# Which granule opens chunk 2: the order of layer 0 and layer 1 in a three-layer interaction network

### Which function is being tuned?

```python
def _cin(x, Ws, bs):                       # x: 512 samples, 32 fields, 32 dims
    h = x
    for i, (W, b) in enumerate(zip(Ws, bs)):   # W0: 128 x (32*32), W1: 128 x (64*32), W2: 1 x (64*32)
        O, H = W.shape[0], h.shape[1]
        z = jnp.einsum('bhd,bmd,ohm->bod', h, x, W.reshape(O, H, F))
        z = jax.nn.relu(z + b[None, :, None])
        if i < n_layers - 1:
            half = O // 2
            h, direct = (z[:, :half, :], z[:, half:, :])
        else:
            direct = z
        directs.append(direct)
    return jnp.sum(jnp.concatenate(directs, axis=1), axis=-1)
```

### What does the change do?

Chunk 2 too takes its granules in the order 1, 0, 2, 3, 4, on every engine. ACT no longer copies the fields of chunk 3 in chunk 1; it does so in chunk 2, behind the high parts of granule 1 and ahead of that of granule 0. The copy for chunk 4 stays where it is in chunk 2. The dropped condition `if i < last` was always true in chunk 1.

```diff
+LATE_LAYER0 = (1, 2)
@@ cin_kernel
     def order(i):
 
-        return (1, 0, 2, 3, 4) if i == 1 else tuple(range(i == last, GRANULES))
+        return (1, 0, 2, 3, 4) if i in LATE_LAYER0 else tuple(range(i == last, GRANULES))
@@ vector, even chunks
-                    if 0 < i < last:
+                    if 0 < i < last and i not in LATE_LAYER0:
                         layer0(i)
                     layer1(i, 1)
                     layer1_d(i, 1)
+                    if i in LATE_LAYER0:
+                        layer0(i)
                     layer1(i, 2)
@@ scalar, chunk 1
                     make_hi(i, 2)
                     make_hi_d(i, 2)
-                    if i + 2 <= last:
-                        copy_fields(i + 2)
                     make_hi(i, 3)
                     make_hi_d(i, 3)
-                    if i < last:
-                        leave_hidden0(i + 1)
+                    leave_hidden0(i + 1)
                     make_hi(i, 4)
@@ scalar, even chunks
                     leave_direct0(i)
-                    if 0 < i < last:
+                    if 0 < i < last and i not in LATE_LAYER0:
                         make_hi(i, 0)
                     make_hi(i, 1)
                     make_hi_d(i, 1)
+                    if i in LATE_LAYER0:
+                        copy_fields(i + 1)
+                        make_hi(i, 0)
                     make_hi(i, 2)
```

### Where does the old version spend its time?

The page is one execution under the profiler, slowest core; times in us unless marked ns, Lnnn a source line. Parts: engine busy times, 40 slices in busy tenths (PEclk is TensorE's granted clock), DMA queues, the critical chain, the costliest instruction groups (busy, mean ns, idle before and its releaser), DMA issues.

```text
span 508.8 us, 6043 instructions
## 1 busy us (share of the span) xinstructions
PE 499.6 (98%) x1982; PEld 362.2 (71%) x1982; DVE 477.1 (94%) x440; ACT 395.8 (78%) x477; POOL 480.0 (94%) x167
## 2 busy tenths in 40 slices
PE   8999999999999999999999999999999999999996
PEld 6456777777777777777777777777777777777774
DVE  3889999999999999999999999999999999999882
ACT  0768887969778797887969788796987879788861
POOL 0698999999999999999999999999999999999992
PEclk9999999999999999999999999999999999999998
DMA  8998898798898978898788889879889898897600
GB/s 307 416 378 324 339 339 318 277 324 319 288 354 287 325 303 302 331 323 334 287 323 290 300 336 346 310 264 321 325 289 351 304 316 303 310 329 289 232 15 22
DMA packets 23646, 153.32 MB, mean 301 GB/s; under 512 B 2688, under 2 KB 4864, under 8 KB 7488
## 3 DMA queue, kind: packets, MB, share of 16 engines
q1 hardware_dynamic: 23616, 152.94, 81.7%
HBM read 152.67 MB, written 0.26 MB: 301 GB/s over the span
## 4 chain that ended last, share of the span: by engine, by line
PE 89%; DMA 6%; ACT 1%; POOL 1%; SPq 1%; DVE 1%; issue 0%; DVEq 0%; ACTq 0%
PE acc L289 20%; PE acc L306 18%; PE acc L294 18%; PE acc L295 17%; PE acc L300 4%; PE acc L299 4%; PE acc L302 4%; DMA xo<-in_x_other 3%; PE u L343 3%; DMA xn<-in_x_near 2%; POOL lo L586 1%; PE acc L368 1%; ACT hi L596 1%; DVE prod L410 0%; SPq L228 0%
## 5 line engine op out<-in xcount | busy, mean ns | idle before, releaser
L586 POOL TENSOR_TENSOR lo<-prod,hi 128x1536 fp32r<-128x1536 f32 (+2 forms) x158 | 474.0, 3114 | 3.2 <-ACT hi L596 3.2
L596 ACT ACTIVATE hi<-prod 128x1536 fp32r<-128x1536 f32 (+2 forms) x158 | 205.8, 1303 | 37.8 <-DVE prod L410 36.7
L294 PE MATMUL acc<-hi,w_hi 128*128 128x512 f32 x407 | 211.5, 520 | 0.0
L410 DVE TENSOR_TENSOR prod<-xo,h 128x1536 f32<-128x1536 f32 (+1 forms) x96 | 186.1, 1938 | 2.0 <-PE acc L306 0.9
L295 PE MATMUL acc<-hi,w_lo 128*128 128x512 f32 x407 | 159.7, 392 | 0.0
L306 PE MATMUL acc<-lo,w_hi 128*128 128x512 f32 x407 | 119.3, 392 | 2.0 <-POOL lo L586 2.0
L294 PEld LDWEIGHTS acc<-hi,w_hi 128*128 128x128 f32 x407 | 76.4, 188 | 42.9 <-issue 25.2
L295 PEld LDWEIGHTS acc<-hi,w_lo 128*128 128x128 f32 x407 | 76.6, 188 | 42.2 <-issue 30.5
L289 PE MATMUL acc<-prod,w1s 128*128 128x512 f32 x204 | 104.3, 596 | 0.8 <-POOL w_lo L580 0.5
L306 PEld LDWEIGHTS acc<-lo,w_hi 128*128 128x128 f32 x407 | 76.2, 188 | 20.1 <-POOL lo L586 3.3
L410 DVE TENSOR_TENSOR prod<-xn,shared 128x2048 f32<-128x2048 f32 x30 | 68.3, 2278 | 1.7 <-issue 1.7
(11 more groups left out here) (54 smaller groups left out, 323.6 us busy)
## 6 DMA issues: line engine op xcount, KB each, us to landing
xo<-in_x_other SPq DMA_DIRECT2D x96, 1024.0 KB, 5.2
xn<-in_x_near SPq DMA_DIRECT2D x30, 1280.0 KB, 5.5
xp<-in_x_pair SPq DMA_DIRECT2D x15, 384.0 KB, 8.0
xt<-in_x_cols SPq DMA_DIRECT2D x16, 128.0 KB, 7.8
xn<-in_x_near SPq DMA_DIRECT2D x2, 768.0 KB, 6.7
xn<-in_x_near SPq DMA_DIRECT2D x2, 512.0 KB, 7.2
w1s<-in_w SPq DMA_DIRECT2D x2, 512.0 KB, 11.2
w_small<-in_w SPq DMA_DIRECT2D x1, 547.5 KB, 5.5
```

The costliest lines, as they stand in the source:

```text
L294: pe.matmul(acc[:, :], w_hi[t], hi[j][:, t, :], start=False, stop=False)
L410: dve.tensor_tensor(prod[:, place(j), 0:whole, :], fields[:, 0:whole, :], by.unsqueeze(1).broadcast_to([P, whole, CHUNK]), ALU.mult).then_ ...
L586: pool.tensor_tensor(lo[j][:, some, :], prod[:, place(j), some, :], hi[j][:, some, :].bitcast(F32), ALU.subtract).then_inc(lo_ready, 1)
L596: act.activation(hi[j][:, some, :], prod[:, place(j), some, :], ACT.Copy).then_inc(hi_ready, 1)
```

### What were the times without the change?

| what | value |
|---|---|
| time, median of 3 runs | 510.6 us |
| the profiled execution: its time, its span | 510.65 us, 508.8 us |
| mean granted TensorE clock | 0.997 of full speed |
| busy share of the span: TensorE, VectorE, ACT, GpSimd | 98%, 94%, 78%, 94% |
| TensorE, 45 to 60 us | 13.66 of 15.00 us busy |
| TensorE, 60 to 480 us | busy throughout |
| one `hi` of 3 tiles, of 2 tiles; one `hi_d` (ACT) | 1.48, 1.05, 0.60 us |
| one copy of fields (ACT); one accumulator half moved out (ACT) | 0.60, 0.67 to 0.69 us |
| `prod` of 4 tiles, of 3 tiles; `prod_d`; sum of direct rows (VectorE) | 2.28, 1.74, 0.68, 1.20 us |
| `lo` of 3 tiles, of 2 tiles (GpSimd) | 3.49, 2.39 us |

### What did the forecast say?

The prediction took TensorE to bound the kernel: the first old wait goes, but a new chain through layer 0 in chunk 2 delays granule 2 by 0.75 us, so 510.6 + 0.75 = 511.3 us, range 510.4 to 512.0 us.

### Did it help?

About level: a run takes 0.41% more time than it did.

The kernel with the change takes 512.73 us (median of 6 runs, 512.35 to 513.21) against 510.56 us before (6 runs, 510.08 to 511.73): ratio 1.0041, 95% interval 1.0028 to 1.0053. It is slower by 2.2 us; the forecast was 511.3 us and at most 512.0 us. The profiled execution took 512.85 us, with a span of 511.1 us.

The account below looks back on a forecast made before the run.

Parts of the forecast that it names:

- the chain that was forecast: Chunk 2: ACT's late copy of the fields delays layer 0's product, its parts and granule 2's low-part matmuls, by 0.75 us.
- The first old wait: Last granule of chunk 1: TensorE's 1.03 us wait for GpSimd goes, as granule 4's high part starts at 41.93, not 43.27 us.
- The chain copy, product, high part, low part: Chunk 2, layer 0: copy ends at 47.7, VectorE's product at 50.0, high part at 51.6, GpSimd's low part at 55.1 us.
- TensorE wants them at 53.1 us and waits 2 us: Chunk 2: TensorE wants GpSimd's three layer 0 tiles at 53.1 us; they end at 55.1 us, so it waits 2 us.
- The size of the forecast chain: Chunk 2: granule 2's low-part matmuls start about 58.65 instead of 57.90 us, a delay of 0.75 us.
- Behind it the delay travels to the end: After granule 2 of chunk 2: GpSimd keeps some slack and the 0.75 us delay reaches the end, giving 511.3 us.
- The change counts only by when TensorE gets through granule 2 of chunk 2: From 57.90 us on TensorE shows no gap until the end, so only its progress up to there sets the time.
- The strongest way to the other side: Chunk 2: layer 0's product some 2 us earlier removes both old GpSimd waits, 1.7 us, giving 508.9 us; faster had 0.13.

### Why was the prediction wrong?

In what follows granule 0 is layer 0 of the next chunk and granules 1 to 4 are layer 1. Of each product ACT makes a high part and GpSimd the low part, but `lo_d`, the low part of the tile that goes through PSUM, is made by VectorE. Starts are counted from a mark, the start of VectorE's product of granule 4 in chunk 1, which the change leaves in place.

**Main cause.** The changed kernel is 2.2 us slower because ACT copies the fields of chunk 3 only behind the high parts of granule 1 in chunk 2, where VectorE needs them 2 us sooner (it stood 1.96 us). With that copy back in chunk 1, and the new order of granules kept, the kernel took 1.0003 of the time before (0.9991 to 1.0015), and with the copy as ACT's first work in chunk 2 it took 0.9997 (0.9985 to 1.0008), against 1.0041 (1.0028 to 1.0053) with the change. In the traces the loss is 2.05 us at layer 0 of chunk 3: 0.90 us for the chain that was forecast, 0.80 us for a late `lo_d` and 0.35 us for TensorE's half clock.

**The first old wait goes: right.** The forecast had ACT free of its 2.58 us wait for a load in chunk 1 and TensorE free of its 1.03 us wait for GpSimd. In the trace ACT starts that high part at 41.99 us (41.93 forecast) and TensorE runs on.

**The chain copy, product, high part, low part: right.** The forecast had the copy end at 47.7, layer 0's product at 50.0, its high part at 51.6 and GpSimd's low part at 55.1 us. The trace has 47.81, 50.19 and 51.70 us, and GpSimd starting at 51.78 us, with 3.5 us of work.

**"TensorE wants them at 53.1 us and waits 2 us": the step that failed.** It looked only for GpSimd's low part of layer 0. But, in the new order, VectorE makes `lo_d` of granule 1 behind the products of layer 0 and of granule 2, and that order stands in the code. So VectorE's wait for the copy stopped TensorE in granule 1 already, for 2.16 us, until 52.51 us, and granule 2's low parts started at 60.15 us where 58.65 us was forecast. Two things came of it that were not in the sum:

- VectorE did `lo_d` after its idle time and not inside it, and its product of granule 4 came 0.8 us later for that (16.54 us behind the mark, against 15.74 us with `lo_d` ahead). With `lo_d` alone moved ahead of layer 0's product the kernel took 1.0023 (1.0012 to 1.0034) of the time before, 511.8 us against 510.4 us. Layer 0 of chunk 3 then began 0.9 us later than before instead of 2.05 us later. So about 1.15 us of the loss hang on this order, the half clock of the next point included. This is read from the starts in the traces; the intervals of the two times, 1.0012 to 1.0034 and 1.0028 to 1.0053, overlap a little.
- TensorE's clock fell to half for 3 us behind the gap. With products of zeros in the gap the clock stayed full and granule 2's low parts came 1.34 us sooner; yet TensorE lost most of it again by layer 0 of chunk 3, 0.75 us in one wait for ACT to empty an accumulator, and the kernel took 1.0036 (1.0023 to 1.0049). The low clock by itself moved layer 0 of chunk 3 by 0.35 us (27.94 against 27.59). This interval too overlaps with that of the change, so the clock's share of the time is read from these starts and not shown by the times.

**The size of the forecast chain: nearly right.** It was summed to 0.75 us. Where the chain stood alone, in the traced execution with `lo_d` ahead, TensorE waited 1.90 us for GpSimd's low part of layer 0 (2 us forecast), and the chain cost 0.82 us at granule 2 and 0.90 us at layer 0 of chunk 3. The median of that kernel is 1.4 us above the kernel before: three of its twelve runs have a mean clock of 0.993 to 0.995, against 0.996 to 0.999 in the others, and are its longest; the half clock seems to have come in these too. The other nine have a median of 511.43 us, 1.06 us above.

**"Behind it the delay travels to the end": right for a delay.** From layer 0 of chunk 3 to the end the kernels before and after need 443.3 and 443.5 us.

**"The change counts only by when TensorE gets through granule 2 of chunk 2": wrong.** With `lo_d` ahead and with products of zeros in the gap, that granule's low parts started 19.11 and 19.13 us behind the mark, but layer 0 of chunk 3 at 26.79 and 27.59 us. There TensorE needs the accumulator that ACT empties by its move of `direct`, and in the second kernel ACT ended that move later, as VectorE was later.

**The strongest way to the other side, 508.9 us if the product came some 2 us sooner: wrong.** With the copy first in chunk 2 the product did start at 45.20 instead of 47.90 us and granule 2's low parts came 1.2 us sooner than before, but the time stayed at 510.4 us, 0.9997 (0.9985 to 1.0008) of the time before. The trace of the kernel before points to the reason: ACT ended its move of `direct` at 65.40 us and TensorE began layer 0 of chunk 3 at 65.50 us. TensorE showed no gap there, as it arrived at nearly the same moment. With the copy first it came earlier and waited 1.58 us for that move. ACT's own time hangs on the fields of chunk 4: it copied them at 54.12 us before and at 54.40 us here, and ended the move 11.28 and 11.03 us after. The load of these fields was issued at 48.50 us before the change and at 45.35 us with the copy first, but took 5.5 us to land in the one and 8.9 us in the other. Why that landing stays near 54 us is left open.

### What carries over to other kernels?

When an engine gets a new wait, list everything that stands behind it in that engine's order, with the consumer of each. The first wait that was overlooked here came through a small 0.68 us operation, two products further on. A small operation that can fall into such a wait should stand ahead of it. And an engine without gaps does not prove slack in what feeds it: compare the end of each producer with the start of its consumer before promising that time gained upstream will reach the end.

### What did the runs show of the hardware?

A gap of 2.16 us on TensorE was followed, about 1 us after work resumed, by 3 us at half clock, though TensorE had been busy for 15.15 of the 15.30 us up to the gap. In the traced execution with `lo_d` ahead TensorE stood 1.90 us in one piece and the clock stayed at 1.00. With products of zeros that nothing reads in the gap it stayed at 1.00 too, and the mean clock of those ten runs lay between 0.996 and 0.999. How regularly the clock falls is open: the mean of the six runs of the change lay between 0.993 and 0.997, and the run with 0.997 was the slowest of them (513.21 us); with `lo_d` ahead three of twelve runs had 0.993 to 0.995. Such a mean is a hint only, as it also holds the end of the program, where the clock is low as well (0.67 in the last 6 us of the change's trace).

In five of the six kernels traced TensorE began to write an accumulator 0.10 or 0.11 us after ACT had ended its read of it. A load of 1280 KB, issued at 48.50 us in one kernel and at 45.35 us in another, landed near 54 us in both.
